# Two edge softmaxes of a graph network on a grid of 128 x 79 instead of 125 x 80

**Profiler page.** The page is one execution under the profiler, slowest core; times in us unless marked ns, Lnnn a source line. Parts: engine busy times, 40 slices in busy tenths (PEclk is TensorE's granted clock), DMA queues, the critical chain, the costliest instruction groups (busy, mean ns, idle before and its releaser), DMA issues. The chain is left out here.

```text
span 4391.8 us, 67315 instructions
## 1 busy us (share of the span) xinstructions
PE 3519.7 (80%) x21804; PEld 2144.6 (49%) x21805; DVE 2160.0 (49%) x5207; ACT 1302.9 (30%) x2233; POOL 1088.3 (25%) x1396
## 2 busy tenths in 40 slices
PE   4850018999999999999999999999999900078988
PEld 3640005665556655565556655665556500055665
DVE  8877135334433444344433444344434200289998
ACT  3531104223332333223322333233322200034444
POOL 2447731000000000000000000000000067466665
PEclk9975559999999999999999999999999955589999
DMA  8862001111111111111111111111111000178887
GB/s 257 256 194 60 3 16 49 52 38 49 41 45 52 40 42 42 56 37 46 38 52 37 52 40 43 53 38 43 43 55 39 24 6 1 28 208 230 235 230 207
DMA packets 147719, 338.13 MB, mean 77 GB/s; under 512 B 81378, under 2 KB 82178, under 8 KB 140030
## 3 DMA queue, kind: packets, MB, share of 16 engines
q1 hardware_dynamic: 112047, 240.87, 18.1%
q0 software_dynamic: 34240, 93.39, 8.9%
q10 hardware_dynamic: 1175, 0.05, 0.0%
HBM read 266.08 MB, written 124.25 MB: 89 GB/s over the span
## 5 line engine op out<-in xcount | busy, mean ns | idle before, releaser
L934 POOL DMA_INDIRECT lay_rows<-parts,lay_idx x200 | 210.1, 1051 | 2533.1 <-PE lay_pz L1177 1615.8
L1211 PE MATMUL lay_pm<-lay_zh,w1h 128*128 128x500 f16 x1920 | 717.6, 374 | 26.5 <-DVE lay_h L1097 21.2
L1212 PE MATMUL lay_pm<-lay_zl,w1h 128*128 128x500 f16 x1920 | 717.9, 374 | 2.1 <-issue 1.7
L1213 PE MATMUL lay_pm<-lay_zh,w1l 128*128 128x500 f16 x1920 | 717.8, 374 | 0.0
L1018 DVE SCALAR_TENSOR_TENSOR lay_zl<-lay_pz,lay_zh 128x400 f16<-128x400 f32 x600 | 319.6, 574 | 708.5 <-ACT lay_zh L1128 708.5
L1128 ACT ACTIVATE lay_zh<-lay_pz 128x400 f16<-128x400 f32 x600 | 298.3, 504 | 1054.7 <-PE lay_pz L1177 1050.9
L1137 ACT ACTIVATE lay_ex<-lay_pm,b1c,scale 128x500 f32<-128x500 f32 x320 | 245.6, 768 | 869.5 <-PE lay_pm L1213 869.5
L1235 PE MATMUL lay_pm<-w2h,lay_gh 128*128 128x512 f16 x1280 | 484.9, 379 | 0.0
L1235 PE MATMUL lay_pm<-w2h,lay_gl 128*128 128x512 f16 x1280 | 483.9, 378 | 0.0
L1235 PE MATMUL lay_pm<-w2l,lay_gh 128*128 128x512 f16 x1280 | 483.4, 378 | 0.0
L1053 DVE TENSOR_SCALAR lay_ex<-lay_ex,scale 128x500 f32<-128x500 f32 x320 | 153.7, 480 | 568.2 <-ACT lay_ex L1137 568.2
(11 more groups left out here) (275 smaller groups left out, 5860.0 us busy)
## 6 DMA issues: line engine op xcount, KB each, us to landing
x<-in_x_dram SPq DMA_DIRECT2D x20, 1500.0 KB, 6.7
out_x<-x SPq DMA_DIRECT2D x100, 288.0 KB
out_own<-h SPq DMA_DIRECT2D x100, 288.0 KB
out_dram<-out_x SPq DMA_DIRECT2D x100, 288.0 KB
nrm_xb<-in_x_dram SPq DMA_DIRECT2D x20, 1344.0 KB
parts<-nrm_parts SPq DMA_DIRECT2D x20, 1344.0 KB
h<-lay_h SPq DMA_DIRECT2D x80, 336.0 KB
nrm_w<-in_L_gnn_W_dram SPq DMA_DIRECT2D x6, 1024.0 KB, 19.3
```

Source lines behind the costliest of these rows:

```text
L1211: pe.matmul(o, c.w1h[:, d, cols], zh[:, d, h], start=(d == 0), stop=False)
L1212: pe.matmul(o, c.w1h[:, d, cols], zl[:, d, h], start=False, stop=False)
L1213: ins = pe.matmul(o, c.w1l[:, d, cols], zh[:, d, h], start=False, stop=(d == DC - 1))
```

**Old kernel.**

| | us |
|---|---|
| median of 3 runs | 4394.83 (4390.88 to 4399.89) |
| the profiled execution | 4393.57 |
| its span in the profile | 4391.8 |
| PE busy | 3519.7 |
| DVE busy | 2160.0 |
| POOL busy | 1088.3 |
| first `sm_gsrc` gather begins, softmax 1 | 298.5 |
| first `sm_gdst` gather begins, softmax 1 | 463.1 |
| first work on both, softmax 1 | 594.2 |
| last `sm_gdst` gather begins, softmax 2 | 3792.0 |
| first work on both, softmax 2 | 3794.89 |
| the record store is issued, softmax 2 | 3815.13 |

**Task.**

```python
as_n = jnp.einsum('nhd,hd->nh', h, a_src)
ad_n = jnp.einsum('nhd,hd->nh', h, a_dst)
e = jax.nn.leaky_relu(as_n[src] + ad_n[dst], NEG_SLOPE)
e_max = jax.ops.segment_max(e, dst, num_segments=N)
ex = jnp.exp(e - e_max[dst])
denom = jax.ops.segment_sum(ex, dst, num_segments=N)
alpha = ex / (denom[dst] + 1e-16)
msg = alpha[:, :, None] * h[src]
out = jax.ops.segment_sum(msg, dst, num_segments=N)
```

**Modification.** The grid of the two softmaxes gets 128 partitions of 79 edges, 10,112 places. The first 126 partitions (`FULL`) are full, the next holds 46 edges (`TAIL`), and 66 places are padding: there `dst` is 1,000,000, which the gather's bounds check skips, so `gdst` is zeroed beforehand, and `src` is 0. The index loads are written anew for this shape, nine in place of six, and all of them wait for five memsets. The record is stored in one DMA of 128 partitions in place of two of 112 and 13, and the padding rows stored apart shrink from 128 to 16. Also the counting of edges beside softmax 1 (`Weights`) has the new shape, by the constants.

```diff
--- before.py
+++ after.py
@@ -38,7 +38,8 @@
 DC = D // 128
 KC = DH // 128
 
-EP, EC = 125, 80
+EP, EC = 128, 79
+FULL, TAIL = E // EC, E % EC
 SN = 500
 NS = N // SN
 TN = 125
@@ -597,7 +598,7 @@
         prev, nxt = m.sb("prev", [EP, EC], I32), m.sb("nxt", [EP, EC], I32)
         gsrc, gdst = m.sb("gsrc", [EP, EC, 2 * H]), m.sb("gdst", [EP, EC, 2 * H])
         record = m.sb("record", [EP, EC, REC])
-        pads = m.sb("pads", [PAD, REC])
+        pads = m.sb("pads", [E + PAD - EP * EC, REC])
         first, cont, pen_f, pen_l = (m.sb(n, [EP, EC]) for n in ("first", "cont", "pen_f", "pen_l"))
         raw, l, ls = (m.sb(n, [EP, H, EC]) for n in ("raw", "l", "ls"))
         a, b, ex, exs = (m.sb(n, [EP, H, EC]) for n in ("a", "b", "ex", "exs"))
@@ -620,29 +621,33 @@
         @block.sync
         def _(sp):
             grid = lambda ap: ap.rearrange("(p c) -> p c", c=EC)
-            sp.dma_start(src[:], grid(io["src"])).then_inc(loaded, 16)
-            sp.dma_start(dst[:], grid(io["dst"])).then_inc(loaded, 16)
-            sp.wait_ge(init, 2)
-
-            sp.dma_start(prev[0:1, 1:EC], dst_line[0:EC - 1].rearrange("(a c) -> a c", a=1)).then_inc(loaded, 16)
-            sp.dma_start(prev[1:EP, :], grid(dst_line[EC - 1:E - 1])).then_inc(loaded, 16)
-            sp.dma_start(nxt[0:EP - 1, :], grid(dst_line[1:E - EC + 1])).then_inc(loaded, 16)
-            sp.dma_start(nxt[EP - 1:EP, 0:EC - 1], dst_line[E - EC + 1:E].rearrange("(a c) -> a c", a=1)).then_inc(loaded, 16)
+            line = lambda ap: ap.rearrange("(a c) -> a c", a=1)
+            last = slice(FULL, FULL + 1)
+            sp.wait_ge(init, 5)
+            sp.dma_start(dst[0:FULL, :], grid(dst_line[0:FULL * EC])).then_inc(loaded, 16)
+            sp.dma_start(src[0:FULL, :], grid(io["src"][0:FULL * EC])).then_inc(loaded, 16)
+            sp.dma_start(dst[last, 0:TAIL], line(dst_line[FULL * EC:E])).then_inc(loaded, 16)
+            sp.dma_start(src[last, 0:TAIL], line(io["src"][FULL * EC:E])).then_inc(loaded, 16)
+
+            sp.dma_start(prev[0:1, 1:EC], line(dst_line[0:EC - 1])).then_inc(loaded, 16)
+            sp.dma_start(prev[1:FULL, :], grid(dst_line[EC - 1:FULL * EC - 1])).then_inc(loaded, 16)
+            sp.dma_start(prev[last, 0:TAIL], line(dst_line[FULL * EC - 1:E - 1])).then_inc(loaded, 16)
+            sp.dma_start(nxt[0:FULL, :], grid(dst_line[1:FULL * EC + 1])).then_inc(loaded, 16)
+            sp.dma_start(nxt[last, 0:TAIL - 1], line(dst_line[FULL * EC + 1:E])).then_inc(loaded, 16)
             if more:
                 more.sync(sp)
-            sp.wait_ge(init, 5)
-            sp.dma_start(rec[E:E + PAD, :], pads[:]).then_inc(stored, 16)
+            sp.wait_ge(init, 8)
+            sp.dma_start(rec[EP * EC:E + PAD, :], pads[:]).then_inc(stored, 16)
             sp.wait_ge(record_ready, 1)
-            rows = rec[0:E, :].rearrange("(p c) w -> p (c w)", c=EC)
-            for lo, hi in row_parts(EP):
-                sp.dma_start(rows[lo:hi], record[lo:hi].rearrange("p c w -> p (c w)")).then_inc(stored, 16)
-            sp.wait_ge(stored, 48)
+            sp.dma_start(rec[0:EP * EC, :].rearrange("(p c) w -> p (c w)", c=EC), record[:].rearrange("p c w -> p (c w)"))\
+                .then_inc(stored, 16)
+            sp.wait_ge(stored, 32)
 
         @block.gpsimd
         def _(pool):
             if more:
                 more.gpsimd(pool)
-            pool.wait_ge(loaded, 96)
+            pool.wait_ge(loaded, 16 * 9)
             for idx, out, sem in ((src, gsrc, got_src), (dst, gdst, got_dst)):
                 for k in range(EC):
                     nc.gpsimd.indirect_dma_start(out[:, k, :], None, table[:, :], bass.IndirectOffsetOnAxis(
@@ -651,13 +656,16 @@
         @block.vector
         def _(dve):
             ch = Chain(dve, chain)
+            nc.vector.memset(dst[:], int(FAR)).then_inc(init, 1)
+            nc.vector.memset(src[:], 0).then_inc(init, 1)
             nc.vector.memset(prev[:], -1).then_inc(init, 1)
             nc.vector.memset(nxt[:], -1).then_inc(init, 1)
+            nc.vector.memset(gdst[:], 0.0).then_inc(init, 1)
             nc.vector.memset(pads[:], 0.0).then_inc(init, 1)
             nc.vector.memset(record[:], 0.0).then_inc(init, 1)
-            dve.wait_ge(init, 4)
+            dve.wait_ge(init, 7)
             nc.vector.memset(pads[:, 9:10], FAR).then_inc(init, 1)
-            dve.wait_ge(loaded, 96)
+            dve.wait_ge(loaded, 16 * 9)
             ch.put(nc.vector.tensor_tensor(first[:], dst[:], prev[:], ALU.not_equal))
             ch.put(nc.vector.tensor_tensor(pen_l[:], dst[:], nxt[:], ALU.not_equal))
             ch.put(nc.vector.tensor_copy(record[:, :, 9], dst[:]))
```

**Predicted.** GpSimd's serial logit gathers were taken to bound both softmax stages. Fewer gathers (-6.5 us), shorter gathers (-83) and added loads and memsets (+3) summed to -87 us, giving 4308 us, range 4290 to 4342.

**Effect.** The kernel now needs 2.3% less time.

The changed kernel takes 4293.67 us (median; 4291.84 to 4296.61 over 4 runs) against 4392.87 us for the kernel before in the same comparison (4390.88 to 4399.89, 4 runs). The ratio is 0.9772, with a 95% interval from 0.9755 to 0.9789: 99.2 us less. The two profiled spans, 4391.8 and 4293.2 us, differ by 98.6 us.

What follows compares the result with a forecast made beforehand.

Steps and rivals of the forecast that it cites:

- The path: Both softmax stages: DVE waits for the logit gathers, 133.9 and 260.4 us idle; GpSimd issues 320 one behind the other.
- The cause: Softmax gathers: 125 rows make them take 1257 to 1265 ns; with 128 rows 1.0 us was expected.
- The rival that long rows of 3,072 bytes explain the quick gathers: Softmax gathers: time grows with rows, 316 x 0.03 = 9.5 us more, ending at 4401 us; no separate chance given.
- the main term: Softmax gathers, both stages: each of 316 gathers gets 0.264 us shorter, 83 us less.
- the four gathers fewer: Softmax gathers: 4 of 320 go, about 1.6 us each with its gap, 6.5 us less.
- the excess stays: First softmax stage: the 30 us that the sm_gsrc gathers take beyond 160 x 1.265 us remain unchanged.
- the gaps between gathers: GpSimd in the softmax stages: idle of 0.36 us per gather was expected to stay.
- The new loads and memsets: Start of each softmax stage: three more small loads and memsets ahead add about 1.5 us each, 3 us.
- under 1 us for the vector work: Softmax vector work: 79 instead of 80 columns gives back under 1 us.

**Why the prediction was right, and where its sizes were off.**

**The path.** The prediction held that GpSimd's gathers bound both softmax stages, as VectorE stood idle for 133.9 and 260.4 us until the last of them had landed. That was right: the stretches of gathers shrank by 47.9 and 53.9 us, and the whole span by 98.6 us in the profiles.

**The cause.** It put the 1.26 us of a gather, against 1.00 us in other stages, on its 125 rows, and expected 1.00 us with 128. That was right and is the main cause of the outcome: with the gathers alone made 128 rows, on the old 125 x 80 grid, the kernel took 4299.3 us against 4397.2 us; with the gathers alone put back to 125 rows, on the new grid, it took 4391.7 us. The rival that long rows of 3,072 bytes explain the quick gathers is out, since gathers of 8-byte rows and of 32-byte rows take 1.00 us too with 128 rows. The prediction gave no reason for the dependence. A run in which the source gathers of softmax 2 took ten row counts from 128 to 64 showed its form: what counts is the share of rows of one DMA engine. The rows are split evenly over the largest number of engines up to 16 that divides them, and one more row in the share cost about 15 ns up to a share of 31 (1.00 us at 8, 1.37 us at 31), somewhat less beyond (1.71 us at 61). For 125 = 5 x 25 this is 25, for 128 it is 8. What GpSimd does in these 15 ns the profile does not show. The Trainium skill, DMA: Bandwidth & Descriptors, section "Why a DMA increments its semaphore by 16 and not by 1", states this choice: the descriptor generator "picks the largest k ≤ 16 that divides both of those dim sizes". The transfers of this case agree, 5 per gather of 125 rows and 16 per gather of 128, at 800 and 256 bytes in softmax 1.

**The size of the main term.** Forecast were 316 x 0.264 = 83 us, with the excess of 30 us in the first stage staying as it was. Busy time fell by 78.6 us, 5.1 us of it for the four gathers fewer, so the term measured 73.5 us. The step that failed is "the excess stays": it grew to 356.1 - 316 x 0.998 = 40.7 us, from 434.7 - 320 x 1.264 = 30.2 us, because VectorE sets the pace of some gathers, and these do not follow their own work. In softmax 1, one gather before and one after, with the VectorE operation that runs beside each:

```profile
303.51 2.24 DVE L508 TENSOR_TENSOR sm_edges<-sm_dstf,sm_thr 125x2000 f32<-125x2000 f32 x1
304.22 2.67 POOL L648 DMA_INDIRECT sm_gsrc<-logit,sm_src  x1 [0.30 <-issue]
307.19 1.26 POOL L648 DMA_INDIRECT sm_gsrc<-logit,sm_src  x1 [0.30 <-issue]
```

```profile
304.01 2.22 DVE L509 TENSOR_TENSOR sm_edges<-sm_dstf,sm_thr 128x1975 f32<-128x1975 f32 x1
304.21 2.88 POOL L653 DMA_INDIRECT sm_gsrc<-logit,sm_src  x1 [0.30 <-issue]
307.40 1.00 POOL L653 DMA_INDIRECT sm_gsrc<-logit,sm_src  x1 [0.30 <-issue]
308.70 2.89 POOL L653 DMA_INDIRECT sm_gsrc<-logit,sm_src  x1 [0.30 <-issue]
```

Beside the counting of the edges (these rows) a pair took 2.67 + 1.26 us before and takes 2.89 + 1.00 us now. The held gather ends 1.14 us after the VectorE operation before, 0.86 us after it now; the quicker gathers only reach the operation earlier and wait longer for its end. A pair of gathers with its gaps comes every 4.5 us in both kernels, as VectorE's pair of operations does. Beside the weight work, gathers of 1.57 us stayed at 1.57 and gathers of 3.02 us at 3.02, where one VectorE operation takes 3.35 us. This is read from the two traces; no run took the vector work away. The Trainium skill, SBUF — State Buffer, section "Who interferes with whom", calls the port pair that VectorE and GpSimd share "an exclusive lock" and says that a VectorE instruction with two inputs in SBUF contends with a GpSimd instruction that reads SBUF. The gathers of over 1.55 us agree, as all of them stand beside operations with two inputs, while gathers beside a reduction of 12.94 us, which has one input, took 1.26 us before and 1.00 us after. No run here separates the lock from another cause.

**The term that was missing.** The prediction let the gaps between gathers stay, at 0.36 us in the mean. This step failed: the mean hid eight pauses of 2.3 to 7.1 us among gaps of 0.30 us, and they went away, 21.7 us that were not in the sum. They follow the share too: they are back with 125-row gathers on the new grid and absent with 128-row gathers on the old one. They stand after 39 gathers and after 78. If each of the 16 engines gets 25 entries per gather and one more for the transfer of 4 bytes, 39 gathers are 1014 entries and 40 are 1040; in the run with ten row counts the pause stood where the same count goes from 988 to 1050. A limit near 1024 entries, counted from the first gather of a side, would fit all these places, and 79 gathers of 9 entries, 711, would never reach it. The one long pause fits a wait for the engines to work entries off: in the 9.6 us up to its end the DMA engines were 91% busy, with weights being loaded, against 5 to 8% around other pauses. That is an inference from three patterns and one long pause, not a tested cause.

**The small terms.** The four gathers fewer were forecast at 6.5 us, and with the gathers left at 125 rows the whole change, these four included, measured 5.6 us (2 to 10), so that nothing is seen of the grid and the store. The new loads and memsets were charged with 3 us; the first gather starts only 0.4 us later in softmax 1, and about half a microsecond later in softmax 2, counted from VectorE's last work before it. In their place the layers took 3.8 us more. At their start TensorE's granted clock reached its upper level later (0.63, 0.74 and 0.91 in the first three slices of 20 us, against 0.77, 0.91 and 1.00), which fits 4.7 us lost there. With 128-row gathers on the old grid the layers took 2884.2 us, as before, and the clock was up after 20 us, so this is no lasting cost of quicker gathers. With 125-row gathers on the new grid the layers took 2889.8 us, though they began as quickly as before the change, so a few microseconds in this stage also come and go without it. What sets either was not followed.

**The sum.** Forecast: -6.5 - 83 + 3, with under 1 us for the vector work, 4308 us. Measured: -6.3 for the gathers fewer, -73.5 for their length, -21.7 for the pauses, +3 for the rest, together -98.5; the kernel took 4293.7 us. The two errors, 10 us too much and 22 us left out, ran against each other, and that they partly cancelled was luck; 4308 us lay 14 us above the result and the range of 4290 to 4342 us held it near its lower end.

**What to carry to other kernels.**

Give an indirect gather a row count that 16 divides, even if padding rows have to be added and thrown away: 3 padding rows in 128 made each gather 21% shorter here, while a grid that fits the data exactly (125 x 80 = 10,000) was the slow one. This pays where GpSimd's issuing of the gathers is what the other engines wait for, as here; it was measured on gathers of 64 to 128 rows. Where a kernel issues hundreds of such gathers in a row, find the largest divisor up to 16 of the row count; 126 or 121 rows are nearly as good as 128, and 125, 124 or 122 are not. And look at single gaps in the timeline before a mean gap is carried over: 0.36 us in the mean was 0.30 us and a few long pauses, and those answered to the change.

**What the runs showed of the hardware that was not expected.**

- Engines that fetch nothing still get transfers. With 125 rows, 5 engines fetched 25 rows each and the 11 others carried 100 bytes, 25 x 4, in every gather; with 128 rows there are none of these.
- The pauses of 2.3 to 2.5 us after 39 gathers with a share of 25 (once 7.1 us, in softmax 1, while the DMA engines were 91% busy), and the absence of any with a share of 8.
- The size of a row makes no difference to the time in which GpSimd issues a gather: 32-byte and 8-byte rows took 1264 to 1266 ns in the median with 125 rows, and 996 to 1000 ns with 128, as did 3,072-byte rows (1000 ns).
